# Cross attention: the value products follow their transposes by three steps instead of two

**Profile.** One profiled execution on the slowest core, in us unless ns is written; L12 is line 12 of the kernel. 1 busy time (PEld: TensorE's weight loads), 2 busy tenths in 40 slices (PEclk: granted clock), 3 DMA queues, 4 the chain that ended last, 5 costly groups with the idle time before them and its releaser, 6 DMA issues. The chain is left out here.

```text
span 3305.6 us, 45359 instructions
## 1 busy us (share of the span) xinstructions
PE 2924.7 (88%) x14112; PEld 2369.9 (72%) x14112; DVE 1896.8 (57%) x3155; ACT 1623.4 (49%) x2870; POOL 1417.7 (43%) x1096
## 2 busy tenths in 40 slices
PE   6889889887699999999499999959898998888984
PEld 5777777776588887888378888847677777766773
DVE  4566565665422212222356676558778788787784
ACT  5666666666311111111145455447656666566561
POOL 3677676677142333333144444410333343243232
PEclk9999999998799999999799999979999999999997
DMA  4334333333410001110227767866344344434441
GB/s 131 87 89 111 98 93 90 93 88 87 150 51 26 16 35 38 38 38 26 89 105 204 198 192 203 233 168 151 103 122 124 115 119 121 120 109 129 124 116 53
DMA packets 224328, 353.95 MB, mean 107 GB/s; under 512 B 28009, under 2 KB 95729, under 8 KB 224258
## 3 DMA queue, kind: packets, MB, share of 16 engines
q1 hardware_dynamic: 224258, 353.07, 37.9%
HBM read 193.58 MB, written 109.07 MB: 92 GB/s over the span
## 5 line engine op out<-in xcount | busy, mean ns | idle before, releaser
L459 POOL TENSOR_TENSOR a_pT_l<-a_pT,a_pT_h 128x512 fp32r<-128x512 f32 (+1 forms) x384 | 418.7, 1120 | 201.1 <-ACT a_pT_h L554 201.1
L2033 ACT ACTIVATE c_pT_h<-c_ps 128x512 fp32r<-128x512 f32 x512 | 304.3, 596 | 231.7 <-PE c_ps L2197 218.8
L2081 DVE TENSOR_TENSOR c_pT_l<-c_ps,c_pT_h 128x512 fp32r<-128x512 f32 x512 | 340.4, 683 | 77.2 <-ACT c_pT_h L2033 76.7
L1009 ACT ACTIVATE m_g_f<-m_bank,m_b 128x512 f32<-128x512 f32 x128 | 88.0, 688 | 573.1 <-PE m_bank L134 573.1
L1060 DVE CAST m_g_h<-m_g_f 128x512 fp32r<-128x512 f32 x128 | 71.1, 560 | 498.8 <-ACT m_g_f L1009 498.8
L2075 DVE TENSOR_REDUCE c_nmax<-c_ps 128x1 f32<-128x1024 f32 x260 | 315.9, 1215 | 62.0 <-PE c_ps L2190 62.0
L953 POOL TENSOR_TENSOR m_g_l<-m_g_f,m_g_h 128x512 fp32r<-128x512 f32 x128 | 167.8, 1313 | 396.9 <-DVE m_g_h L1060 396.9
L2197 PE MATMUL c_ps<-identity,c_pr 128*128 128x128 f32 x2048 | 317.4, 279 | 18.8 <-DVE c_pT_l L2081 8.9
L2023 ACT ACTIVATE c_pr<-c_ps,c_nmax 128x1024 f32<-128x1024 f32 x260 | 289.6, 1114 | 71.2 <-DVE c_nmax L2075 69.2
L2197 PEld LDWEIGHTS c_ps<-identity,c_pr 128*128 128x128 f32 x2048 | 256.2, 143 | 93.6 <-DVE c_pT_l L2081 15.6
L2206 PE MATMUL c_ps<-c_pT_l,c_VS 128*128 128x512 f32 x512 | 232.0, 453 | 81.6 <-DVE c_pT_l L2081 61.9
(11 more groups left out here) (244 smaller groups left out, 7348.5 us busy)
## 6 DMA issues: line engine op xcount, KB each, us to landing
c_KS<-k_halves SPq DMA_DIRECT2D x67, 512.0 KB
c_VS<-v_halves SPq DMA_DIRECT2D x66, 512.0 KB, 4.6
v_halves<-p_V SPq DMA_DIRECT2D x16, 2048.0 KB, 7.2
c_QS<-q_halves SPq DMA_DIRECT2D x67, 256.0 KB
c_KM<-k_halves SPq DMA_DIRECT2D x67, 256.0 KB
a_QS<-a_q_h SPq DMA_DIRECT2D x256, 64.0 KB, 2.0
a_KS<-a_k_h SPq DMA_DIRECT2D x256, 64.0 KB, 2.0
k_halves<-p_kT_h SPq DMA_DIRECT2D x32, 512.0 KB, 7.8
```

The lines of the kernel that those rows point to most:

```text
L459: pool.tensor_tensor(pT_l[:, m % 2, piece(j)], pT[:, m % 2, piece(j)], pT_h[:, m % 2, piece(j)].bitcast(F32), ALU.subtract).then_inc(pl_re ...
L2033: act.activation(pT_h[:, (m * KT + k) % RING, :], bank[bank_of(n)], ACT.Copy).then_inc(ph_ready, 1)
L2081: dve.tensor_tensor(pT_l[:, slot, :], bank[bank_of(n)], pT_h[:, slot, :].bitcast(F32), ALU.subtract)\
```

**Old kernel.**

| | before |
|---|---|
| median of 3 runs | 3308.62 us (3306.91 to 3312.48) |
| profiled execution, its own time | 3307.44 us |
| its span | 3305.6 us |
| PE busy | 2924.7 us, 88% |
| VectorE busy | 1896.8 us, 57% |
| ScalarE busy | 1623.4 us, 49% |
| GpSimd busy | 1417.7 us, 43% |
| value products with the low half, L2206 | x512, mean 453 ns |
| value products with the high half, L2207 | x512, mean 400 ns |
| low half, VectorE L2081 | x512, mean 683 ns |
| high half, ScalarE L2033 | x512, mean 596 ns |
| score maximum, VectorE L2075 | x260, mean 1215 ns |

**Reference program.**

```python
x = _layernorm(x + _L0_attn_ref(x, ...))               # linear attention, MLP
x = _layernorm(x + _L0_xattn_ref(ctx_1024, x, mask, ...))
x = _layernorm(x + _L0_ffn_ref(x, ...))                # quantised linear layer

# inside _L0_xattn_ref
sim = jnp.einsum('bhid,bhjd->bhij', qn, kn)
sim = jnp.where(full_mask[:, None, None, :], sim, neg)
attn = jax.nn.softmax(sim.astype(jnp.float32), axis=-1).astype(sim.dtype)
out = jnp.einsum('bhij,bhjd->bhid', attn, v)
out = out.transpose(0, 2, 1, 3).reshape(b, nl, INNER)
return out @ W_out + b_out
```

**Patch.**

`LAG`, the number of steps by which `value_step` trails the transpose in the list, goes from 2 to 3. All engines take their order from that list, so the value products on TensorE, the copy of the head's upper output half on ScalarE, its addition on VectorE, and the inverse's transposes ("i") each stand one step later. The rings keep their sizes.

```diff
     RING = 6
-    LAG = 2
+    LAG = 3
     SCORE_STEPS = (1, 2, 4, 5)
     BETWEEN = (0, 1, 1, 2)
     HELD = ('y', 'x', 'z', 'i', 'o')
...
                 if h * KT + k >= LAG:
                     order += value_step(h * KT + k - LAG)
...
             order.append(("l", H2 - 1, KT - 1))
             for at in range(H2 * KT - LAG, H2 * KT):
                 order += value_step(at)
```

**Forecast.** TensorE was taken to set the pace (148.29 of 165 us busy), VectorE next at 81%. 84 stalls at 0.35 us gave 29 us, roughly half lost, leaving about 15: 3294 us, 8 times in 10 between 3279 and 3309.

**After the run.** New time over old: 1.0031, so close to no change.

The kernel became slower: 3319.42 us median of 13 runs (3313.38 to 3325.50) against 3306.91 us (3305.77 to 3312.48) for the kernel before in the same comparison. The ratio is 1.0031, with a 95% interval from 1.0024 to 1.0039, which is 8 to 13 us.

What follows compares the result with a forecast made beforehand.

Steps and rivals of the forecast that it cites:

- the value of a stall: Cross attention: one value pair (0.46 us) runs inside each low-half wait instead of behind it, 0.35 us each, 84 x 0.35 = 29 us.
- half for a busy VectorE: Roughly half the 29 us is lost where VectorE has a queue and at each batch's end, leaving about 15 us.
- The bank wait stays, since the count between is the same.: TensorE's 15.0 us wait for the output bank stays: same count of transposes and scores between one head's last product and next's first.
- The named way to the slower side: VectorE's output addition and inverse's drain fall behind a later low half, holding the ring: 0.4 us in 64 heads, about 26 us.

Runs made afterwards that it cites:

- the later pair: Against the changed kernel, value products 0 and 1 of each head one more step late, behind the fourth score tile: 3327.71 us, ratio 1.0060.

**Why the prediction was wrong.**

The forecast was 3294 us, faster by 15; the change cost 8 to 13 us.

Some terms first. In each of its eight steps a head has a group of transposes on TensorE, a rounded high half of them copied by ScalarE, the low half that is left over made by VectorE, and a pair of value products on TensorE, one for each half. Four of the steps also carry a score tile of the next head, which VectorE reduces and ScalarE exponentiates. The value pairs of a head add up in one output bank, and the handover is the work that drains it for the next head. A turn of the loop runs from the end of one head's last exponential to the end of the next head's.

**The main cause.** The change moves the first two value pairs of a head from step 3, ahead of the third score tile, to step 4, behind it, and the handover and the inverse's work one step later on ScalarE, VectorE and GpSimd. In heads 3 and 4 of each batch, where the previous batch's normalisation also runs, this lengthens the loop: head 3 from 14.52 to 15.14 us, head 4 from 17.29 to 17.97 us. That is 0.62 + 0.68 = 1.3 us a batch, 9 us over seven batches. With the old order restored in these two heads alone (and in the last two steps ahead of them) and the change kept everywhere else, the kernel took 3300.45 us, 0.9978 of the kernel before (0.9969 to 0.9987); with the change in these two heads alone it took 3317.18 us (1.0029, from 1.0018 to 1.0039). So the loss is theirs, directly and through the clock.

**Head 3: the pairs came behind a wait instead of inside it.** The third score tile must wait for ScalarE to free its banks, until 8.07 us into the turn before and 7.92 after. Before, the two pairs ran inside this wait and TensorE idled 0.26 us before the tile; after, it idled 1.54 us and then still had the two pairs to do before the fourth tile, which started 11.02 us into the turn instead of 10.41. The pairs had lost the wait twice over: they stood behind the tile in the list, and their output bank came free only 9.35 us into the turn instead of 6.27, since ScalarE's copy of the last head's output now stood behind an exponential. No run moved the one without the other, so which of the two alone would cost the 0.6 us is open. With only the middle of each head late and the handover as before, head 3 took 14.51 us; with only the handover late it took 15.15.

**Head 4: small VectorE operations held by GpSimd.** With the inverse's work later, GpSimd's last adds came later too, and VectorE's multiplication of 128x4 numbers took 1.02 us instead of 0.17, ending within 0.03 us after GpSimd's add. Before the change another small operation, two places ahead of it, was drawn out in the same way, to 0.56 us. The group of four begins 13.24 us into the turn in every kernel measured, and takes 1.11 us before and 1.79 after: that is the 0.68 us of head 4. The two went together in every run: where the multiplication took about 1.0 us, head 4 took 17.93 to 17.99 us, but for one batch with twice the usual half clock (the change, the same with the old order at the batch end, the late handover alone, the later pair, the change in heads 3 and 4 alone), and where it took 0.17 us (before, only the middle late, heads 3 and 4 undone), 17.28 to 17.31 us. The clock isn't behind it: two of these runs show 17.96 and 17.97 us in batches at full clock. The Trainium skill (GPSIMD Engine Reference, section Key points) says that the two engines share their SBUF interfaces, with contention for some VectorE instructions; the trace fits, but no run changed the GpSimd work by itself, so the sharing is inferred and not shown.

**The clock made up the rest.** From batch 1 on, the attention of the changed kernel had 58.0 us at half clock against 37.5, among them a stretch in head 7 of six batches, 22.56 us instead of 21.00. Summed over the profiled executions, the lengthening at half clock came to about 13 us after and 9 us before, so 4 to 5 us of loss beside the 9 to 10 of order. With the old order in heads 3 and 4 it was only 10.2 us at half clock. So the clock followed the order, and it is the larger part of what makes that kernel faster than the one before: of the 7.5 us that its attention gained over batches 1 to 7, the turns at full clock give about 2.5 (0.47 us a batch in head 5, up to 0.1 either way elsewhere). What lowers the clock at which place stays open: the changed kernel and that one both wait 1.92 us for the output bank in head 7 of all seven batches, and the clock fell there in six of them and in two.

**The step that failed: the value of a stall.** The forecast took 84 waits of a value product for its low half, held that one pair would now run inside each, worth 0.35 us, 29 us in all, and halved that. The waits of the value products did shrink as said, from 61.9 to 9.1 us, but the transposes' wait for the same data rose from 8.9 to 56.0, and the first transpose's wait for the last exponential from 3.4 to 22.0 us. The true gain outside heads 3 and 4 was nil: batch 0 took 25.17 us a pair of heads before and 25.25 after. What sets the pace is the loop from a head's last exponential through its first transpose to the next head's fourth score tile, its reduction and its exponential, and in the list there are five value pairs from that exponential to the fourth tile in both orders. Where the two orders meet in the kernel with heads 3 and 4 undone, one turn has only four, and it takes 11.73 us instead of 12.19: there a pair's 0.46 us was really won. Counted from the trace before the change, 31.7 of the 61.9 us lay behind the fourth tile, beside that chain. There TensorE now comes sooner to a transpose that can't start. In the changed kernel it idled 0.84 us before the first transpose after head 3, waiting for the exponential, while the low half of the value pair behind it had been ready for all but 0.1 us of that. The Trainium skill (PSUM — Partial Sum Buffer, section Engine vs sequencer instructions) says that matmuls start and complete in program order, and the trace agrees. Another 29.2 us lay on the chain, ahead of the fourth tile, and there the gain was used up by other engines' pace. In head 3 of batch 6 the next head's first score tile started 0.45 us sooner in its turn (2.20 us in), its exponential only 0.14 us sooner. Where it went in the other heads wasn't followed. The forecast never asked on which side of the chain the 84 stalls lay, nor what else the chain waits for; it took off half for a busy VectorE (132.93 of 165 us), and nothing was left.

**"The bank wait stays, since the count between is the same."** The total did stay near (15.0 and 16.8 us), but not the place. The same transposes and scores in another sequence are not the same schedule: the step with no value pair fell on a step with a score tile before, and on one without after, so that two transpose groups ran back to back and the pairs came after the tile. That is where head 3's loss sits.

**The named way to the slower side was half right.** It spoke of VectorE's later output addition and inverse, at 0.4 us in each of 64 heads, 3334 us. Later inverse work was indeed half of the order's loss, but by way of GpSimd and in one head of eight; the chance given to slower, 0.10, was far too low.

**Rivals that fell.** A longer drain at the end of each batch: with the old order there the kernel still took 3320.49 us. Lateness in itself being harmless: with only the middle of each head late it took 3319.00 us, since the first transpose then waited for the last exponential with a ready product behind it (23.9 us in all) and the fourth tile's reduction began 1.67 us after the tile instead of 1.21. Later handover being always worse, or always better behind the score tiles: alone it gained 0.14 us a pair in batch 0, and with the first pairs behind the fourth tile the kernel was slowest, 3327.71 us.

**What to carry to other kernels.**

Before pricing a stall, find the loop that closes (here last exponential to last exponential) and see whether the stall lies on it or beside it; a wait that a reordering removes often returns at the next instruction of the same queue. Taking a value pair out of the closing stretch shortened the turn by 0.46 us here, while moving pairs about inside it gave nothing. In an in-order queue, look at which independent work stands ahead of each wait on another engine, and when its own buffers come free, step by step and in every variant of the loop body, as the same shift can be neutral in six heads and cost 0.6 us in the two that carry extra work. A uniform parameter such as a lag may then be best set per step: here three steps of lag with two in the two crowded heads gave 3300.45 us.

**What the runs showed of the hardware.**

A VectorE multiplication of 128x4 float32 by a constant took 0.17 us alone and 0.99 to 1.03 us when GpSimd was adding two 128x512 tiles; it ended 0.02 to 0.03 us after an add. The maximum of 128x4 with a constant, drawn out to between 0.38 and 0.62 us in all eight kernels, ended 0.02 to 0.03 us after one too, while a reciprocal of 128x4 took 0.18 us during an add as well as without one. The turns of the loop repeated within 0.1 us over batches, so that single profiles placed a loss of 0.6 us in one head, where whole-run times of one kernel spread from 3313 to 3325 us. And half-clock stretches fell at the same place of batch after batch (head 7, 22.56 us in six of seven), so an order could earn or lose about 1.5 us a batch by the clock alone.
